# Causal attention: the inverse row sums as three bf16 parts, turned in 12 columns and spread over the heads by a table of ones

### What is the reference?

```python
q = (x @ Wq + bq).reshape(b, s, H, DK).transpose(0, 2, 1, 3)
k = (x @ Wk + bk).reshape(b, s, H, DK).transpose(0, 2, 1, 3)
v = (x @ Wv + bv).reshape(b, s, H, DV).transpose(0, 2, 1, 3)
scores = jnp.einsum('bhqd,bhkd->bhqk', q, k) / np.sqrt(DK).astype(np.float32)
reweighted = jnp.abs(scores)
logits = jnp.where(causal, reweighted, -jnp.inf)
w = jax.nn.softmax(logits, axis=-1)
o = jnp.einsum('bhqk,bhkd->bhqd', w, v)
return o.transpose(0, 2, 1, 3).reshape(b, s, H * DV) @ Wo + bo
```

### What does the change do?

GpSimd splits the eight inverse sums of a group and a row of tokens into three bf16 parts instead of repeating them. TensorE turns the 12 columns (3 parts of 4 heads) of each of two token tiles with a bf16 identity, right after the weights of the step; ScalarE copies the 12 rows into SBUF as bf16; TensorE multiplies them with a 12 x 128 table of ones, which adds the parts and repeats each head over its 64 rows. The copy of the bank and the multiplication after it stay. The table is one more constant that is loaded, and GpSimd turns it into bf16 at the start of attention.

```diff
-        wide, inverse = sb("wide", [P, 2, TB, 4, DH]), sb("inverse", [P, 2, 512])
+        parts, rest = sb("parts", [P, 2, TB, 3, 4], BF16), sb("rest", [P, 2, TB, 4])
+        partsT, pick = sb("partsT", [12, 2, S], BF16), sb("pick", [12, 2, P], BF16)
+        inverse = sb("inverse", [P, 2, 512])
@@ gpsimd
+            pool.wait_ge(*m.loads["latent attention"].done)
+            nc.gpsimd.tensor_copy(pick[:], m.pick[0:12, :].rearrange("k (j e) -> k j e", j=2)).then_inc(pick_ready.sem, 1)
@@ spread(i, g)
-                nc.gpsimd.tensor_copy(wide[:, g % 2], rtotal[:, :, 4 * g:4 * g + 4].unsqueeze(3).to_broadcast([P, TB, 4, DH]))\
-                  .then_inc(wide_ready.sem, 1)
+                own, part = rtotal[:, :, 4 * g:4 * g + 4], lambda k: parts[:, g % 2, :, k, :]
+                nc.gpsimd.tensor_copy(part(0), own).then_inc(part_steps.sem, 1)
+                pool.wait_ge(*part_steps(i, 3 * g + 1))
+                nc.gpsimd.tensor_tensor(rest[:, g % 2], own, part(0), ALU.subtract).then_inc(part_steps.sem, 1)
+                pool.wait_ge(*part_steps(i, 3 * g + 2))
+                ones = m.ones_wide[:, 0:4 * TB].rearrange("p (t h) -> p t h", t=TB)
+                nc.gpsimd.tensor_tensor(part(1), rest[:, g % 2], ones, ALU.mult).then_inc(part_steps.sem, 1)
+                pool.wait_ge(*part_steps(i, 3 * g + 3))
+                nc.gpsimd.tensor_tensor(part(2), rest[:, g % 2], part(1), ALU.subtract).then_inc(parts_ready.sem, 1)
@@ tensor
-            def totals(i, g, last_batch=False):
-
-                pe.wait_ge(*wide_ready(i, g + 1))
+            def parts_turn(i, g, last_batch=False):
+
+                pe.wait_ge(*parts_ready(i, g + 1))
...
+                for t in range(TB):
+                    last = nc.tensor.matmul(ps_r[0:12, t * P:(t + 1) * P], parts[:, g % 2, t].rearrange("p k h -> p (k h)"),
+                                            m.ident_bf[:], start=True, stop=True)
+                last.then_inc(parts_done.sem, 1)
+
+            def totals(i, g):
+
+                pe.wait_ge(*partsT_ready(i, g + 1))
                 for j in range(2):
-                    for t in range(TB):
-                        at = j * S + t * P
-                        last = nc.tensor.transpose(ps_r[:, at:at + P],
-                                                   wide[:, g % 2, t, 2 * j:2 * j + 2, :].rearrange("p h d -> p (h d)"), m.ident)
+                    last = nc.tensor.matmul(ps_r[:, j * S:(j + 1) * S], pick[:, j, :], partsT[:, g % 2, :],
+                                            start=True, stop=True)
                 last.then_inc(rows_done.sem, 1)
@@ batch, tensor
                     turn(i, n, end)
+                    if n in (2, 4, 6):
+                        parts_turn(i, n // 2 - 1, end)
+                    elif n == 0 and prev is not None:
+                        parts_turn(prev, 3)
                     if n:
                         values(i, n - 1)
                     elif prev is not None:
@@ scalar
             def inverse_rows(i, g):
+                act.wait_ge(*parts_done(i, g + 1))
+                nc.scalar.copy(partsT[:, g % 2, :], ps_r[0:12, 0:S]).then_inc(partsT_ready.sem, 1)
                 act.wait_ge(*rows_done(i, g + 1))
```

More of the change, by code:

```diff
@@ L1594, in attention @@
         wtsT_done, wtsT_ready = sem("wtsT_done", NP), sem("wtsT_ready", NP)
-        rtotal_ready, wide_ready, rows_done, rows_ready, oT_ready = sem("rtotal_ready", 4), sem("wide_ready", 4), sem("rows_done", 4), sem("rows_ready", 4), sem("oT_ready", 4)
+        pick_ready, part_steps, parts_ready = sem("pick_ready"), sem("part_steps", 12), sem("parts_ready", 4)
+        parts_done, partsT_ready = sem("parts_done", 4), sem("partsT_ready", 4)
+        rtotal_ready, rows_done, rows_ready, oT_ready = sem("rtotal_ready", 4), sem("rows_done", 4), sem("rows_ready", 4), sem("oT_ready", 4)
         y_done, y_taken = sem("y_done"), sem("y_taken")
@@ L1610, in spread @@
                 if not isinstance(i, int) or i or g >= 2:
-                    pool.wait_ge(*rows_done(i, g - 1))
+                    pool.wait_ge(*parts_done(i, g - 1))
                 nc.gpsimd.tensor_tensor(idle[:, g:g + 1], m.eps[:, 0:1], m.minus_one[:, 0:1], ALU.mult)
-                nc.gpsimd.tensor_copy(wide[:, g % 2], rtotal[:, :, 4 * g:4 * g + 4].unsqueeze(3).to_broadcast([P, TB, 4, DH]))\
-                  .then_inc(wide_ready.sem, 1)
+                own, part = rtotal[:, :, 4 * g:4 * g + 4], lambda k: parts[:, g % 2, :, k, :]
[7 more added lines that the diff above has]
+                nc.gpsimd.tensor_tensor(part(2), rest[:, g % 2], part(1), ALU.subtract).then_inc(parts_ready.sem, 1)
             def batch(i, prev):
@@ L1757, in _ @@
             pe.wait_ge(*xT_ready(0))
+            pe.wait_ge(*pick_ready(0))
             project_k(0, 0, 0)
@@ L1803, in batch @@
                     elif n == 4:
-                        totals(i, 1, end)
+                        totals(i, 1)
                         if not end:
@@ L1829, in _ @@
             batch(NB - 1, NB - 2, None)
+            parts_turn(NB - 1, 3)
             values(NB - 1, NP - 1)
@@ L2938, in program @@
         m.mask_q, m.mask_k = sb("mask_q", [P, 3 * P], BF16), sb("mask_k", [P, 3 * P], BF16)
-        m.iota = const("iota")
+        m.iota, m.pick = const("iota"), const("pick")
         m.rank, m.multiples = const("rank"), const("multiples")
@@ L3040 @@
     ("mask_rows", 3 * P), ("mask_cols", 3 * P),
-    ("levels", 6 * 32),
+    ("levels", 6 * 32), ("pick", 2 * P),
 ])
@@ L3067, in constants @@
     c["mask_cols"][:, 0:P] = c["mask_cols"][:, 2 * P:] = np.tril(np.full((P, P), NEG), -1)
+    for k in range(12):
+        c["pick"][k, k % 4 * DH:(k % 4 + 1) * DH] = 1.0
     r, t = np.arange(P)[:, None] % 32, np.arange(32)[None, :]
```

### What did one profiled run look like?

How to read it: one execution, slowest core, us unless ns; L and a number is a source line. 1 busy time by engine, 2 the same in 40 slices (tenths; PEclk the granted TensorE clock), 3 DMA queues, 4 the chain that set the end, 5 groups by cost and what they waited for, 6 DMA issues and landing times. The chain is left out here.

```text
span 1713.4 us, 33768 instructions
## 1 busy us (share of the span) xinstructions
PE 1259.4 (74%) x10348; PEld 857.4 (50%) x10348; DVE 1012.8 (59%) x3594; ACT 830.4 (48%) x2049; POOL 458.0 (27%) x721
## 2 busy tenths in 40 slices
PE   4999758888586499999995888857816755945376
PEld 3666524444475266666663444446713444833265
DVE  3666556676643577676673766665335865348453
ACT  2555325555363466666662455535625523634343
POOL 1111131111374111111113111126631324323542
PEclk9999959999599699999997889978967875967588
DMA  4000040000112400000000000001120001010012
GB/s 141 12 12 12 10 136 4 6 6 3 38 54 69 140 5 4 3 3 3 6 1 10 7 7 6 3 25 42 48 60 1 2 2 40 29 33 0 16 40 70
DMA packets 47909, 47.46 MB, mean 28 GB/s; under 512 B 6968, under 2 KB 40384, under 8 KB 47808
## 3 DMA queue, kind: packets, MB, share of 16 engines
q1 hardware_dynamic: 41664, 33.62, 6.4%
q0 software_dynamic: 6144, 12.60, 2.5%
HBM read 28.50 MB, written 11.53 MB: 23 GB/s over the span
## 5 line engine op out<-in xcount | busy, mean ns | idle before, releaser
L1146 ACT ACTIVATE lt_wts<-lt_psum_keys 128x768 f32<-128x768 f32 x128 | 104.2, 814 | 95.5 <-PE lt_psum_keys L985 95.5
L1261 DVE TENSOR_REDUCE lt_mx<-lt_psum_rows 128x2 f32<-128x256 f32 x136 | 57.2, 421 | 109.5 <-PE lt_psum_rows L985 109.2
L475 POOL DMA_INDIRECT rows_y<-e_acc,e_p_index x96 | 93.1, 970 | 96.6 <-DVE e_acc L506 83.1
L467 POOL DMA_INDIRECT e_xg<-rows_x,e_p_index x96 | 94.7, 986 | 90.6 <-DVE e_p_index L438 62.5
L1867 ACT ACTIVATE at_wts<-at_masked,at_nmax 128x128 f32<-128x128 f32 (+1 forms) x256 | 112.7, 449 | 0.4 <-DVE at_nmax L1947 0.4
L1448 PE MATMUL e_psum_bank<-e_xg,e_w 128*128 x624 | 94.1, 296 | 24.1 <-DVE e_hT L1545 12.8
L1955 DVE COPY at_wtsT<-at_psum_turned 128x384 f32<-128x384 f32 x128 | 65.3, 552 | 69.2 <-PE at_psum_turned L1709 69.2
L1448 PEld LDWEIGHTS e_psum_bank<-e_xg,e_w 128*128 128x128 f32 x624 | 80.1, 201 | 40.2 <-issue 40.2
L1858 ACT ACTIVATE at_sizes<-at_psum_bank 128x384 f32<-128x384 f32 x128 | 55.8, 488 | 91.7 <-PE at_psum_bank L1674 91.3
L506 DVE SCALAR_TENSOR_TENSOR e_acc<-e_psum_bank,e_p_mask,e_acc 128x128 f32 x124 | 43.5, 350 | 90.0 <-PE e_psum_bank L2543 57.1
L1262 DVE TENSOR_REDUCE lt_mx<-lt_psum_rows 128x2 f32<-128x512 f32 x136 | 92.4, 680 | 0.0
(11 more groups left out here) (448 smaller groups left out, 3512.0 us busy)
## 6 DMA issues: line engine op xcount, KB each, us to landing
e_acc<-rows_y SPq DMA_DIRECT2D x24, 256.0 KB, 4.0
rows_x<-e_xg SPq DMA_DIRECT2D x16, 256.0 KB, 2.3
lt_xin<-tokens SPq DMA_DIRECT2D x20, 128.0 KB, 2.0
e_W<-in_L_ffn_w SPq DMA_DIRECT2D x2, 1024.0 KB, 7.1
e_W<-in_L_ffn_W SPq DMA_DIRECT2D x1, 2048.0 KB
e_xg<-rows_x,e_p_index POOLq DMA_INDIRECT x96, 2.5
rows_y<-e_acc,e_p_index POOLq DMA_INDIRECT x96, 2.2
la_xin<-tokens SPq DMA_DIRECT2D x9, 128.0 KB, 2.0
```

What stands on the lines that cost most here:

```text
L467: self.nc.gpsimd.indirect_dma_start(self.xg[:, b, :], None, self.m.rows_x, at)\
L475: self.nc.gpsimd.indirect_dma_start(self.m.rows_y[0:self.places.K * ROWS_X, :], at, self.acc[:, b, :], None)\
L1146: nc.scalar.activation(wts[:, n % 4, :, :], key_unit[:, :, 0:3 * P], ACT.Exp, scale=float(DL) ** -0.5).then_inc(key_free.sem, 1)
L1261: nc.vector.tensor_reduce(mx[:, 0, two], unit[:, :, 0:P], AX.X, ALU.max)
```

### What were the times without the change?

| what | us |
|---|---|
| median of 3 runs | 1717.14 |
| runs | 1713.7 to 1717.89 |
| profiled execution, its own time | 1715.27 |
| its span in the profile | 1713.4 |
| attention's first and last transposes of the repeated inverses start at | 600.9, 907.6 |
| TensorE, VectorE, ScalarE, GpSimd busy, whole span | 1259.4, 1012.8, 830.4, 458.0 |

### What was predicted before the run?

The prediction took TensorE to set attention's pace, busy 36.87 of 40 us. It added 32 groups x 1.13 = 36 us of stall to the kernel before, giving 1753 us, range 1736 to 1765.

### Did it help?

The kernel now needs 2.1% more time.

The changed kernel takes 1754.62 us against 1717.43 us before (medians), a ratio of 1.0209 with a 95% interval of 1.0185 to 1.0233: 37 us slower.

The account below looks back on a forecast made before the run.

Parts of the forecast that it names:

- The main cause: In attention, TensorE waits for ScalarE's copy of the 12 rows, issued after the next pair's weights; rows ready about 694.43, TensorE there 693.04.
- The size per group: Per group of four heads, TensorE's projections start at about 694.7 to 694.85 instead of 693.49, 1.2 to 1.35 us later.
- The sum: Over attention's 32 groups, 32 x 1.13 = 36 us lost, with a little absorbed at the ends of the batches.
- That little is absorbed: Later waits inside an attention step move along with the projections and absorb little; a little is absorbed at batch ends.
- GpSimd off the path: In attention, GpSimd's four short operations per group start a step earlier and are off the path; no time counted.
- the other branch: ScalarE reaches the copy before TensorE finishes the values: no stall, 32 x 0.15 us saved, 1712 us; faster by over 0.3%: 0.05.

### Why was the prediction right, and which step was not?

**The main cause, as predicted: TensorE stands still for a copy that lies behind the next pair's exponentials in ScalarE's list.** In the changed kernel TensorE waited 34.8 us for that copy, 31 times, 1.2 us at the longest; from the first to the last group of four heads attention took 339.2 us and not 306.2. The wait put alone into the kernel before, with the old transposes kept, made it 1760.00 us, against 1718.54 us with the same copy and no wait and 1717.40 us with neither. With the copy moved ahead of the exponentials the changed kernel took 1734.75 us and not 1754.62, and 22.7 of the 33.0 us in attention were back. Both directions point to the order for most of the loss, and not to the amount of work.

The Trainium skill, page "PSUM — Partial Sum Buffer", section "Engine vs sequencer instructions", says that ScalarE's queue is strictly first in, first out, and that matmuls start in program order. The trace of the changed kernel agrees, in the step n = 4 of one sequence: the turned rows were in PSUM at 707.85, the copy began at 709.39, behind the exponentials, and TensorE's projections came at 710.10, behind the two bf16 matmuls that needed the copy.

**The size per group.** The forecast was that TensorE's projections, which stand behind the two bf16 matmuls, start 1.2 to 1.35 us later. In the step n = 4 of one sequence, read in both traces, it was 1.29 us (3.34 us from the first turn of the step, after 2.05). Its terms came out: ScalarE's copy of the 12 rows began 2.63 us after that first turn (2.62 expected from where the copy of the inverses stood), it took 0.345 us (0.37 expected), and the two bf16 matmuls took 0.32 us (0.25, for which no row was given, to 0.42 expected). The sum said 36 us and the measured difference is 37 us, but they agree more closely than their parts, and that is luck: attention between its first and last group lost 33.0 us, 1.06 a group where the sum counted 1.13. The profiled execution lost another 6.5 us ahead of the first copy of the inverses. Of these 3.4 lie in stages that the change does not touch; in the other 3.1 lie the first group's own stall, 0.85 us, and a lower granted clock (0.81, 0.90 before).

**That little is absorbed.** The sum counted 1.13 us a group and not 1.2 to 1.35, which leaves 2 to 7 us in all to be absorbed at the ends of the sequences. The amount was right and the place was not. TensorE's waits for VectorE's copy of the projected values fell from 6.5 to 1.8 us, 8 times in each trace: once a sequence, in the step behind its first group, and not at its end. Its waits for VectorE's copy of the turned weights, 6.9 us, and for ScalarE's queries, 5.4 us, stayed as they were. The stall without the first group's 0.85 us, some 0.08 us of more work in each of 31 groups, and what was absorbed make 34.0 + 2.5 - 4.7 = 31.8 us by estimate, most of the 33.0.

**GpSimd off the path.** The forecast was that GpSimd's four short operations do not hold TensorE up. In that step n = 4 the last part was ready 4.7 us before TensorE took it; in one group of 32, the last, TensorE waited 0.5 us for it.

**The step that failed: the price of the other branch.** For the case that the stall does not come, the prediction held that the change saves about 0.15 us a group, because two bf16 matmuls take 0.25 to 0.4 us where four float32 transposes took 0.45, and so gave 1712 us. It left the two turns of 12 columns out of that price. In the trace of the changed kernel the turns move TensorE's next work by 0.21 us and the two bf16 matmuls by 0.32, together 0.53 us against 0.45. With this work exchanged for the old transposes and GpSimd's four operations in place, but without ScalarE's copy and TensorE's wait for it, the kernel took 1723.55 us, against 1717.64 us for the kernel before, and attention from first to last group took 310.2 us, 4.0 us longer than before. There was no gain for the copy to spoil.

**What stays open.** With the copy moved ahead 10.3 us of the loss in attention remain. About 4 of them are the exchange of work just priced. That the other 6 come from the exponentials and inverses that the copy pushes back is read from waits and was not isolated: VectorE waited 18.9 us for the inverses (3.2 before), and TensorE's waits for VectorE and ScalarE ahead of turning the weights rose from 9.8 to 18.1 us. The kernel before, with only a copy added that nobody waits for, lost 3.6 us in attention and its VectorE waited 12.7 us for the inverses, but that copy stands behind the exponentials and not ahead of them. In two of the experiments (the copy moved ahead, and the exchange of work without the copy) the stages behind attention took 6 us longer than in the profile before, in two others 0.5 us less and 3.1 us more. In the first two TensorE was busy 5.1 and 6.6 us longer there, with the same 4673 matmuls and a mean granted clock of 0.77 and not 0.78; whether the clock or the change is behind that was not settled.

### What carries over to other kernels?

Before splitting one step into two with a round trip through another engine, look up where in that engine's list the new instruction will stand and what lies ahead of it: a copy of 0.34 us cost over a microsecond a group, because 1.75 us of exponentials were issued first. Price every instruction that an exchange adds, the small ones too, by how far it moves the engine's next work and not by the elements that it touches. A cheap test is to put the suspected wait alone into the old kernel.

### What did the runs show of the hardware?

- Small matmuls were not cheap in line. Four float32 transposes of 128 columns took 0.45 us from first weight load to the next work; two bf16 turns of 12 columns took 0.21 and two bf16 matmuls of 256 columns 0.32, of which 0.21 was issue ahead of the next float32 weights.
- ScalarE's copy of 12 x 256, float32 to bf16, took 0.345 us in the changed kernel (0.361 with the copy moved ahead), that of 128 x 256, float32 to float32, 0.372 us: a tenth of the partitions saved at most a fourteenth of the time. The two also differ in the type that they write.
- VectorE and GpSimd stretched each other. Before, GpSimd's normalization and VectorE's masking started 0.01 us apart:

```profile
641.85 0.90 POOL L216 TENSOR_TENSOR at_xh<-at_xs,at_mv 128x256 f32<-128x256 f32 x1
...
641.86 0.42 DVE L1947 CUSTOM_DVE_ANT_0 at_masked<-at_sizes,consts 128x256 f32<-128x256 f32 x1
...
642.21 0.69 DVE L1947 CUSTOM_DVE_ANT_0 at_masked<-at_sizes,consts 128x128 f32<-128x128 f32 x1
```

  GpSimd took 0.90 us, where the same operation takes 0.61 at its shortest, and VectorE's next, smaller masking 0.69 us, where others take 0.28. After, the timeline has:

```profile
697.65 0.61 POOL L216 TENSOR_TENSOR at_xh<-at_xs,at_mv 128x256 f32<-128x256 f32 x1
...
697.66 0.88 DVE L1974 CUSTOM_DVE_ANT_0 at_masked<-at_sizes,consts 128x256 f32<-128x256 f32 x1
```

  Here GpSimd's operation takes 0.61 us and VectorE's masking twice as long. It was so in two of the first seven sequences; in the other five GpSimd took 0.90 us as before. Over attention the mean of the 128 x 256 masking rose from 418 to 434 ns and that of the 128 x 128 one fell from 307 to 301 ns, 121 times each, some 1.2 us together. The Trainium skill, page "Trainium Architecture — The Big Picture", section "What this means for kernel authors", says that these two engines share a port pair under an exclusive lock. The durations fit that: in each pair that starts together one instruction keeps its usual time and the other is stretched. What decides which one was not tried.
